# The first attention of a macaron block: states of head pairs in 64 columns, made on four column strips, and read by two row tiles of 64

## What was changed

1. The state is kept as 64 columns (`PAIR`): the two heads whose 32 partitions form a quarter of the array share them. `state` becomes [128, 2, 64].
2. The new states are made by eight matmuls (line 1925 of the changed kernel) in the place of two: for each s four column strips of 32 weight columns (32 of the keys' columns), each with 64 moving columns of values (its own pair of heads).
3. VectorE's two additions to the state have 64 columns each in place of 256.
4. GpSimd's mask writes the state twice beside itself, each copy with its own mask, so `state_m` is [128, 2, 128]: 256 elements of each partition in place of 512. `heads` is built accordingly by one addition in the place of a copy.
5. The states' part of the output (line 1909 of the changed kernel) is four matmuls of 64 rows and 128 weight columns, on the upper and the lower half of the array's rows. All four come ahead of the sixteen matmuls of the part within the chunk and ahead of the wait for `a_kept`.
6. The two halves k of `ps_o` now lie in two banks. To make room, the new states and the variance share a bank (`ps_vs`). So the new states wait for `lnv_made` of the step before, and the variance waits for `s_added` of its own step. In the listings below, the new states therefore go by the name attn_attend_ps_v.

```diff
--- before.py
+++ after.py
@@ -1683,18 +1683,23 @@
             .then_inc(self.constants_cast, 1)
 
 
+PAIR = 2 * DV
+
+
 def attend(nc, name, x, con, w, qd, kn, kd, v, gT, decay, spare, ew, ahead):
 
 
     with Scope(nc, name) as sc:
         ps_a = sc.psum("ps_a", [P, 4, 2, 2, P])
-        ps_o = sc.psum("ps_o", [P, KD, 2, P])
-        ps_s = sc.psum("ps_s", [P, 2, D])
-        ps_v = sc.psum("ps_v", [P, KD, 2, P])
+        ps_os = sc.psum("ps_o", [P, KD, 512])
+        ps_o = ps_os[:, :, 0:2 * P].rearrange("p k (s q) -> p k s q", s=2)
+        ps_vs = sc.psum("ps_v", [P, 512])
+        ps_v = ps_vs.rearrange("p (k s q) -> p k s q", k=KD, s=2)
+        ps_s = ps_vs[:, 0:2 * PAIR].rearrange("p (s d) -> p s d", s=2)
         ps_w = sc.psum("ps_w", [P, 2, D])
         wo = sc.sb("wo", [P, KD, D])
         causal = sc.sb("causal", [P, P], I32)
-        heads = sc.sb("heads", [P, D])
+        heads = sc.sb("heads", [P, 2 * PAIR])
         eps = sc.sb("eps", [P, 1])
         waiter = sc.sb("waiter", [P, 1])
         q_even = sc.sb("q_even", [P, 2, 2, 2, P])
@@ -1703,8 +1708,8 @@
         k_row = sc.sb("k_row", [P, 2, 2, P])
         v_row = sc.sb("v_row", [P, 2, 2, D])
         att = spare[:, 0:2 * 2 * 2 * H * P].bitcast(F32).rearrange("p (a s h q) -> p a s h q", a=2, s=2, h=H)
-        state = sc.sb("state", [P, 2, D])
-        state_m = sc.sb("state_m", [P, 2, D])
+        state = sc.sb("state", [P, 2, PAIR])
+        state_m = sc.sb("state_m", [P, 2, 2 * PAIR])
         cent = sc.sb("cent", [P, 2, KD, 2, P])
         sq = sc.sb("sq", [P, KD, 2, P])
         lnv = rstd = sq
@@ -1765,7 +1770,10 @@
                         stage(c + 1, 1 - p)
                         pool.wait_ge(s_added, c + 1)
                         pool.wait_ge(o_made, c + 1)
-                        g.tensor_tensor(state_m[:], state[:], heads[:].unsqueeze(1).to_broadcast([P, 2, D]),
+                        wide = [P, 2, 2, PAIR]
+                        g.tensor_tensor(state_m.rearrange("p s (n d) -> p s n d", n=2),
+                                        state[:].unsqueeze(2).to_broadcast(wide),
+                                        heads.rearrange("p (n d) -> p n d", n=2).unsqueeze(1).to_broadcast(wide),
                                         ALU.mult).then_inc(s_masked, 1)
 
                 g.memset(ew.wr[:], 0.0)
@@ -1822,8 +1830,9 @@
                 vec.memset(eps[:], EPS)
                 vec.tensor_copy(causal[:], con[:, C_CAUSAL:C_CAUSAL + P])
                 vec.memset(att[:], 0.0)
-                vec.tensor_copy(heads.rearrange("p (h d) -> p h d", d=DV),
-                                con[:, C_HEADS:C_HEADS + H].unsqueeze(2).to_broadcast([P, H, DV]))\
+                low, high = (con[:, C_HEADS + n:C_HEADS + n + H // 2].unsqueeze(2).to_broadcast([P, H // 2, DV])
+                             for n in (0, H // 2))
+                vec.tensor_tensor(heads.rearrange("p (h d) -> p h d", d=DV), low, high, ALU.add)\
                     .then_inc(constants_made, 1)
                 dve.wait_ge(constants_made, 1)
                 dve.wait_ge(zeroed, 1)
@@ -1852,13 +1861,13 @@
                         stage(c + 1, 1 - p)
                     act.wait_ge(o_made, c + 1)
                     after(act, w_made, c - 1)
-                    nc.scalar.activation(cent[:, p], ps_o[:], ACT.Copy).then_inc(centered, 1)
+                    nc.scalar.activation(cent[:, p], ps_o, ACT.Copy).then_inc(centered, 1)
                     act.wait_ge(centered, c + 1)
                     after(act, on_made, c)
                     nc.scalar.activation(sq[:], cent[:, p], ACT.Square, scale=DV ** -0.5).then_inc(squared, 1)
 
                     act.wait_ge(var_made, c + 1)
-                    nc.scalar.activation(lnv[:], ps_v[:], ACT.Ln, bias=eps[:, 0:1]).then_inc(lnv_made, 1)
+                    nc.scalar.activation(lnv[:], ps_v, ACT.Ln, bias=eps[:, 0:1]).then_inc(lnv_made, 1)
                     act.wait_ge(lnv_made, c + 1)
                     nc.scalar.activation(rstd[:], lnv[:], ACT.Exp, scale=-0.5).then_inc(rstd_made, 1)
 
@@ -1893,11 +1902,15 @@
                     if not end:
                         after(pe, s_masked, c)
                         after(pe, centered, c)
+                        half = P // KD
+                        for s in range(2):
+                            for k in range(KD):
+                                rows = slice(k * half, (k + 1) * half)
+                                mm(ps_o[:, k, s, :], state_m[rows, s, :], q_all[rows, p, s, :],
+                                   start=s == 0, stop=False, skip_group_check=True)
                         for s in range(2):
                             pe.wait_ge(a_kept, 2 * c + s + 1)
                             for k in range(KD):
-                                mm(ps_o[:, k, s, :], state_m[:, s, k * P:(k + 1) * P], q_all[:, p, s, :],
-                                   start=True, stop=False, skip_group_check=True)
                                 for n in range(P // DV):
                                     h = k * (P // DV) + n
                                     ins = mm(ps_o[n * DV:(n + 1) * DV, k, s, :],
@@ -1905,15 +1918,20 @@
                                              start=False, stop=True, skip_group_check=True)
                         ins.then_inc(o_made, 1)
                         after(pe, s_added, c)
+                        after(pe, lnv_made, c)
                         for s in range(2):
-                            ins = mm(ps_s[:, s, :], k_row[:, p, s, :], v_row[:, p, s, :], start=True, stop=True)
+                            for r in range(P // QUAD):
+                                cols = slice(r * QUAD, (r + 1) * QUAD)
+                                ins = mm(ps_s[cols, s, :], k_row[:, p, s, cols],
+                                         v_row[:, p, s, r * PAIR:(r + 1) * PAIR], start=True, stop=True,
+                                         skip_group_check=True)
                         ins.then_inc(s_made, 1)
                     if ahead:
                         products(c + 1, 1 - p)
                     if not end:
 
                         pe.wait_ge(squared, c + 1)
-                        after(pe, lnv_made, c)
+                        pe.wait_ge(s_added, c + 1)
                         mm(ps_v.rearrange("p k s q -> p (k s q)"), con[:, C_SAME:C_SAME + P],
                            sq.rearrange("p k s q -> p (k s q)"), start=True, stop=True).then_inc(var_made, 1)
                     if behind:
```

## The program it belongs to

```python
# 8 heads, 16 key numbers and 32 value numbers each; chunks of 128 rows; 16 chunks in a sequence
A = jnp.einsum('bhnid,bhnjd->bhnij', qd, k * jnp.exp(-gkc))
o_intra = jnp.einsum('bhnij,bhnjv->bhniv', jnp.where(mask, A, 0.0), v)
def step(S, inp):
    qd_c, kd_c, v_c, dl = inp
    o1 = jnp.einsum('bhcd,bhdv->bhcv', qd_c, S)
    S = dl[..., :, None] * S + jnp.einsum('bhcd,bhcv->bhdv', kd_c, v_c)
    return (S, o1)
o = o_inter + o_intra          # o_inter: the o1 of all chunks
o = (o - mu) / jnp.sqrt(var + EPS)
o = jax.nn.silu(g) * o
return o @ Wo
```

## The kernel as it stood

| | |
|---|---|
| median of 3 runs | 1115.69 us (1108.85 to 1122.56) |
| the profiled execution | 1114.38 us |
| its span, first to last instruction | 1112.5 us |
| TensorE busy, whole span | 980.2 us (88%) |
| VectorE, ScalarE, GpSimd busy | 720.9, 551.0, 378.6 us |
| `attend`, from its first instruction to the next stage's | 364.9 to 509.4 us of the span |

### Profiler output for the unedited kernel

One profiled execution on the slowest core, in us unless ns is written; L12 is line 12 of the kernel. 1 busy time (PEld: TensorE's weight loads), 2 busy tenths in 40 slices (PEclk: granted clock), 3 DMA queues, 4 the chain that ended last, 5 costly groups with the idle time before them and its releaser, 6 DMA issues. The chain is left out here.

```text
span 1112.5 us, 17325 instructions
## 1 busy us (share of the span) xinstructions
PE 980.2 (88%) x5222; PEld 602.2 (54%) x5240; DVE 720.9 (65%) x2533; ACT 551.0 (50%) x1066; POOL 378.6 (34%) x452
## 2 busy tenths in 40 slices
PE   6999699979999799998999898956778899994886
PEld 4756566645565366665756666532334466553442
DVE  4588333137885467665688533159987699974885
ACT  6621233325666645547722333326667555534893
POOL 3106767820000223323105777801111156531110
PEclk9999799998999699999999999987889899996998
DMA  9859978864440802004246888757420000000012
GB/s 326 322 179 316 161 201 228 156 171 152 152 151 0 319 32 95 38 38 143 79 160 123 188 199 189 134 185 240 152 75 1 1 0 1 0 1 0 21 57 76
DMA packets 79656, 140.73 MB, mean 126 GB/s; under 512 B 16304, under 2 KB 47392, under 8 KB 77472
## 3 DMA queue, kind: packets, MB, share of 16 engines
q1 hardware_dynamic: 64224, 117.57, 30.8%
q0 software_dynamic: 15360, 22.29, 13.3%
HBM read 82.17 MB, written 58.72 MB: 127 GB/s over the span
## 5 line engine op out<-in xcount | busy, mean ns | idle before, releaser
L737 POOL DMA_INDIRECT ffn_sums<-ffn0a_xT,ffn0a_into x40 | 62.7, 1567 | 19.9 <-issue 9.3
L737 POOL DMA_INDIRECT ffn_sums<-ffn0b_xT,ffn0b_into x40 | 62.6, 1564 | 14.7 <-issue 9.5
L2291 PE MATMUL main_ps_k<-dense_first_xb,main_w 128*128 128x512 bf16 x112 | 37.8, 410 | 17.5 <-ACT ffn1a_silu L2226 8.3
L2716 PE MATMUL main_ps_k<-mixing_first_xk,mixing_wk 128*128 128x512 f32 (+1 forms) x96 | 47.0, 613 | 4.2 <-POOL main_opened_mark L1962 4.2
L1768 POOL TENSOR_TENSOR attn_attend_state_m<-attn_attend_state,attn_attend_heads 128x512 f32<-128x512 f32 x15 | 19.1, 1274 | 88.4 <-DVE attn_attend_state L1811 82.9
L2721 PE MATMUL attn_ps_r<-mixing_first_xr,mixing_wr 128*128 128x512 f32 (+1 forms) x96 | 46.2, 605 | 0.0
L1193 DVE TENSOR_TENSOR ffn0b_h<-ffn0b_sg,ffn0b_ps_b 128x160 f32<-128x160 f32 x32 | 10.3, 321 | 54.9 <-ACT ffn0b_sg L1028 54.8
L1193 DVE TENSOR_TENSOR ffn0a_h<-ffn0a_sg,ffn0a_ps_b 128x160 f32<-128x160 f32 x32 | 10.3, 321 | 54.2 <-ACT ffn0a_sg L1028 54.1
L2731 PE MATMUL attn_ps_y<-mixing_wv,attn_out 128*128 128x256 f32 (+1 forms) x192 | 43.0, 379 | 1.2 <-ACT attn_yn L2673 1.2
L866 PE MATMUL ffn0b_ps_b<-ffn0b_early,main_x 128*128 128x160 f32 x256 | 41.3, 305 | 2.6 <-DMA main_x<-w_experts 2.3
L888 PE MATMUL ffn0a_ps_b<-main_x,ffn0a_h 128*32 128x256 f32 (+2 forms) x144 | 43.5, 403 | 0.0
(11 more groups left out here) (498 smaller groups left out, 2682.3 us busy)
## 6 DMA issues: line engine op xcount, KB each, us to landing
main_spare<-ffn_sums SPq DMA_DIRECT2D x28, 1024.0 KB, 5.4
main_x<-w_experts SPq DMA_DIRECT2D x16, 1536.0 KB, 7.0
ffn_sums<-main_lent SPq DMA_DIRECT2D x36, 512.0 KB, 6.0
ffn_sums<-main_x SPq DMA_DIRECT2D x28, 512.0 KB, 4.1
ffn_rows<-ffn0a_early SPq DMA_DIRECT2D x8, 512.0 KB, 9.3
main_spare<-ffn_sums SPq DMA_DIRECT2D x8, 512.0 KB, 4.7
ffn_rows<-ffn0b_early SPq DMA_DIRECT2D x8, 512.0 KB, 2.9
x_out<-main_x SPq DMA_DIRECT2D x8, 512.0 KB, 2.9
```

Source lines behind the costliest of these rows:

```text
L737: g.indirect_dma_start(out=sums[:, :], out_offset=IndirectOffsetOnAxis(ap=into[:, at, j:j + 1], axis=0), in_=ys[:, n % NY, :], in_offset=N ...
L2291: ins = mm(ps[:], wt[:, k, m * P:(m + 1) * P], xb[:, p, k, :], start=k == 0, stop=k == KD - 1)
L2716: ins = mm(ps_k[0:rows, m % 2], wk[:, k, at:at + rows], xk[:, p, k, :], start=k == 0, stop=k == KD - 1)
```

## Expected

PE, busy without a hole, was taken to bound the attention's steps; steady steps fall from 7.81 to 5.89 us. Savings of 1.8 + 25.0 + 1.25 = 28.0 us off the 1115.69 median give 1087.7 us, range 1080 to 1102.

## On the chip

Change in run time: -2.4%.

The changed kernel takes 1087.62 us (median of 4 runs, 1086.99 to 1091.35) against 1114.68 us (4 runs, 1108.85 to 1122.56). The ratio is 0.9758, with a 95% interval from 0.9725 to 0.9791: 2.4% faster, 27.1 us. The forecast was 1087.7 us.

What follows compares the result with a forecast made beforehand.

Steps and rivals of the forecast that it cites:

- States' part and its changes of kind: Output's first matmuls: eight passes on two overlapping row tiles, four rounds plus changes of kind, 0.73 us.
- The part within the chunk: Output's second matmuls: 32 passes in eight rounds with no change of kind inside, 0.89 us.
- New states: PE's state-making matmuls: 16 passes of 64 columns on four strips, from 1.06 us to 0.36 with change of kind.
- Additions: DVE's two additions to the state: from 0.87 us to 0.47.
- GpSimd's mask: POOL's masking of the state: halved to some 0.64 of 1.27 us, with over 2 us of room.
- TensorE's own path: Sum of PE's matmul work in one steady step, without waits: 5.74 us.
- The chain that is late next: Variance to variance, waiting for ACT's copy and square behind the output: sets the step at 5.89 us.
- The added wait: Variance waits for s_added: DVE's loop of 5.71 us stays hidden under 5.89 by 0.18.
- The sum: Whole attention: step 0 saves nothing, step 1 1.8, steps 2 to 14 25.0, last 1.25; together 28.0 us.
- A: Rival, steady steps: passes no denser than before or tiles not overlapping, 6.36 us a step, 1094.3 us; chance 0.22.
- C: Rival, behind the attention: a transfer ending when it did before takes back the gain, 1115 us; chance 0.06.
- B: Rival, PE's granted clock: rises later or falls to 1.2 GHz in steps, up to 1162 us; chance 0.06.

Runs made afterwards that it cites:

- 4: Changed kernel with ScalarE squaring straight out of ps_o before copying it to cent: 1083.61 us, ratio 0.9732, steps of 5.74 us.
- 5: New states' eight matmuls issued twice, in the changed kernel and in the one that squares first: 1091.92 and 1086.67 us, steps 5.96 us in both.
- 6: Changed kernel with a 512-column DVE addition on constants ahead of the additions to the state: 1097.02 us, steps of 6.22 and 6.25 us.
- 1: Kernel before with only the states' matmuls moved to the head of each step: 1098.08 us, ratio 0.9857, steps of 6.82 us.
- 2: Changed kernel without row tiles: mask written in four copies, states' part on 128 rows again: 1091.03 us, ratio 0.9794, steps of 6.17 us.
- 7: Kernel that squares first plus two 512-column matmuls on constants ahead of the last output weights: 1081.28 us, ratio 0.9709; second profile 1080.22 us.
- 3: Changed kernel with loops over s and k swapped, so two matmuls of one row tile follow each other: 1087.29 us, steps of 5.93 us.

## Afterwards

### Why the prediction was right

**The parts of a step.** States' part and its changes of kind 0.73 us: measured 0.64 to the part within the chunk and 0.09 more ahead of it. The part within the chunk 0.89: 0.90. New states with their change of kind 0.36: 0.34. Additions 0.47 for two: 0.47. GpSimd's mask 0.64: 0.73, hidden, as it ends at 444.47 and the next states' part starts only at 446.88. TensorE's own path 5.74 us: 5.74, once the squares are out of the way (4).

**The chain that is late next.** 5.89 us predicted, 5.92 measured. That it is copy and square that hold the variance is shown by the wait's name, by 4 (the step falls to 5.74) and by 5 (0.22 us of added work costs 0.04 in one kernel and 0.22 in the other). The 0.03 us are the steps of 5.96, every second one, of which the sum knew nothing: there ACT starts 0.08 us later behind the output (442.79 - 441.56 = 1.23 us after the part within the chunk began, in the next step 1.15). Why is open; the kernel before has the same alternation ahead of its copy, hidden there, and the kernel of 4 does not have it.

**The added wait.** Priced at 5.71 us for DVE's loop, 5.64 measured (6). It does hide. Two of its terms were off against each other: the addition starts 443.19 - 442.58 = 0.61 us behind the second gating instruction, where the sum took that one's whole 0.69, and PE follows the addition's end after 0.15 us, where it took 0.10.

**The sum.** From first to last logarithm it was 115.87 us and is 88.03: 27.84 saved, with 28.0 expected of steps 1 to 15. Step 1 gave 1.96 (1.8 expected), steps 2 to 14 gave 24.6 (25.0), the last one 1.24 (1.25). Step 0 gave nothing, as its products again wait for ScalarE:

```profile
382.13 0.61 ACT L1853 ACTIVATE attn_attend_v_row<-attn_v 128x512 f32<-128x512 f32 x1
...
382.85 2.09 PE L1895 MATMUL attn_attend_ps_a<-attn_attend_q_even,attn_attend_k_all 32*128 32x256 f32 x16 [5.85 <-issue]
...
386.64 0.71 PE L1909 MATMUL attn_attend_ps_o<-attn_attend_q_all,attn_attend_state_m 64*128 64x128 f32 x8
386.75 0.69 ACT L1870 ACTIVATE attn_attend_sq<-attn_attend_ps_v,attn_attend_eps 128x512 f32<-128x512 f32 x1 [2.86 <-PE attn_attend_ps_v L1935]
...
387.29 1.08 PE L1916 MATMUL attn_attend_ps_o<-main_spare,attn_attend_v_row 128*32 128x128 f32 x32
...
389.44 0.57 ACT L1864 ACTIVATE attn_attend_cent<-attn_attend_ps_o 128x512 f32<-128x512 f32 x1
...
390.73 1.12 PE L1935 MATMUL attn_attend_ps_v<-attn_attend_sq,main_con 128*128 128x512 f32 x2
```

For step 1 the number came out and the reason did not. The prediction hung its variance on TensorE's output at half clock. The trace shows ScalarE's own row of work: behind the logarithm of step 0 (386.75) it has the exponential and four copies to do and reaches the output at 389.44 without a wait, while 1.15 to 1.23 us behind the part within the chunk (387.29) it could have been there at about 388.5. So TensorE's speed does not count here. The first distance of two logarithms is 5.15 us in 1 and 2 as well, with slower outputs, and 5.21 us in the second profile of 7, where the states' part of step 1 still takes 1.23 us at 1.2 GHz.

**The rivals.** A (passes no denser than before, or tiles that do not overlap, 6.3 us a step) is refuted: 48 passes go out between 441.56 and 442.80 us, 26 ns each, and 2 shows the overlap. Its price had a weak row behind it: the output was not the densest part before, since the products had 16 passes in 1.07 us, 0.067 each, and 82 of those take 5.5 us. C (taken back by a transfer) is refuted by the stage's end, at 483.26 us for 509.42. B, the clock, was right in kind and wrong in place. After 5.85 us of idle time the clock rose earlier in this profile than before, not later: the stretch from 384 to 392 us has 0.85 where it had 0.69, and the states' part of step 1 above already takes 0.71 us, its length at 2.4 GHz. In the kernel's second profile (7) it rose only behind that part, 19.3 us after ScalarE's first copy, as in the kernel before (19.4), so the earlier rise is no work of the change. The clock fell in the last step, which the prediction said would simply move along:

```profile
476.00:484.00 8.00, 4.84 (x13) 3.07 (x12) 3.42 (x10) 3.74 (x5) 0.23 (x3) 0.79 0.00 0
```

The last step took 1.63 us more by it, nearly all of the difference between the 27.84 above and the 26.16 us by which the stage ended earlier in this profile. The span's saving is only 23.0 us, since everything behind the attention took 606.2 us against 603.1. In the profiles of all kernels this rest lies between 598 and 607 us, with the same code, and stretches at 1.2 GHz fall differently in each. The measured 27.1 us average over that. The forecast saving was 28.0 us; that the forecast time met the median within 0.1 us is luck, as the kernel before has a median of 1114.68 us with its fourth run and had 1115.69 when the sum was made. One slip in the prediction did no harm: its first list gives the output 3.2 us, the rows give the 2.99 that its sum uses.

**A rule weighed before.** The Trainium skill's page TensorEngine Tiling (Array Packing), in Performance Considerations, would have had 16 small passes cost 0.40 us, by the prediction's estimate; 5 measured 0.22. The trace does not agree for passes that go to different strips. The Trainium skill's page TensorE: Matmul & The Clock Gate, in Part 3, says that matmuls start and end strictly in program order, and only weight loads are pulled ahead. In 3 the states' part, written half by half, takes 0.65 us as in the written alternation (0.64), which is four rounds of two passes; strictly in the order of the code, the second matmul would have held up the two of the other tile. Here too the trace does not agree.

### What to carry to other kernels

Before narrowing operands, group small matmuls by their shape on the array: each there-and-back between two kinds cost 0.33 us (1), and regrouping alone gave over half of this gain. When the busiest engine gets faster, add up the other loops beforehand, each from its own wait back to itself; here the next one stood 0.18 us above the engine's own path (5.92 and 5.74), and swapping two instructions removed it. A bank shared to make room is free only as long as both new waits have cover: write down how much (0.25 to 0.28 us here), since the next improvement will use it.

### What the runs showed of the hardware that was not expected

Two matmuls of one row tile written one behind the other do not hold up the other tile: 0.65 us for eight passes in either order. Matmuls on 128x32 strips went out 48 passes in a row in 1.24 us, 26 ns each over both kinds, and 16 more passes of 64 columns cost 0.22 us, 14 ns each (5). And the clock after an idle stretch is no plain function of how long the engine stood: the same 2.11 us in the last step were followed by 1.2 GHz in one execution of the changed kernel and by 2.4 GHz in another (7), and the rise in step 1 came 16.5 us after ScalarE's first copy in one and 19.3 us in the other.
